# Attention scores from projected queries and keys, two heads in the two row halves of TensorE

**Profile.** One profiled execution on the slowest core, in us unless ns is written; L12 is line 12 of the kernel. 1 busy time (PEld: TensorE's weight loads), 2 busy tenths in 40 slices (PEclk: granted clock), 3 DMA queues, 4 the chain that ended last, 5 costly groups with the idle time before them and its releaser, 6 DMA issues.

```text
span 2315.5 us, 55153 instructions
## 1 busy us (share of the span) xinstructions
PE 2246.0 (97%) x17386; PEld 2069.5 (89%) x17387; DVE 1556.8 (67%) x5213; ACT 1381.2 (60%) x2926; POOL 709.6 (31%) x989
## 2 busy tenths in 40 slices
PE   8899999999999999999999999999999999999975
PEld 7798998989999999999999999999999999999974
DVE  5576767677766676666766766666666766776651
ACT  4465656565666666666666666666666666666643
POOL 3142424333232232322223232222332223233223
PEclk9899999999999999999999999999999999999986
DMA  3140403123000000000000000000000000000000
GB/s 105 48 121 21 142 13 111 56 72 98 7 7 7 7 5 7 7 7 7 7 7 7 7 7 7 4 5 7 7 7 7 7 7 7 7 7 7 3 4 5
DMA packets 53732, 56.51 MB, mean 24 GB/s; under 512 B 5841, under 2 KB 51633, under 8 KB 53553
## 3 DMA queue, kind: packets, MB, share of 16 engines
q1 hardware_dynamic: 44464, 43.26, 6.4%
q10 hardware_dynamic: 9216, 12.59, 1.8%
HBM read 51.63 MB, written 4.19 MB: 24 GB/s over the span
## 4 chain that ended last, share of the span: by engine, by line
PE 92%; issue 4%; POOL 2%; DVE 1%; ACT 1%; DMA 0%; POOLq 0%; SPq 0%; DVEq 0%; ACTq 0%
PE O L616 19%; PE G L561 5%; PE S L572 5%; PE F L842 5%; PE S L573 5%; PE S L583 5%; PE S L574 5%; PE F L845 5%; PE M L699 4%; PE Y L530 3%; PE Y L532 3%; PE Y L531 3%; PE S L530 2%; PE S L531 2%; PE S L532 2%
## 5 line engine op out<-in xcount | busy, mean ns | idle before, releaser
L1139 DVE TENSOR_REDUCE negm<-G 128x2 bf16<-128x512 f32 x512 | 351.7, 687 | 288.8 <-PE G L561 283.2
L616 PE MATMUL O<-V,Ex 128*128 128x129 f32 x4096 | 500.5, 275 | 0.1
L616 PEld LDWEIGHTS O<-V,Ex 128*128 128x128 f32 x4096 | 478.8, 192 | 0.3 <-issue 0.3
L913 ACT ACTIVATE Ex<-S 128x512 f32<-128x512 f32 x512 | 277.3, 593 | 196.5 <-PE S L583 195.9
L1151 DVE SCALAR_TENSOR_TENSOR acc<-O,rden,acc 128x128 f32<-128x128 f32 x960 | 292.7, 347 | 17.1
L899 ACT ACTIVATE yh<-Y 128x512 fp32r<-128x512 f32 x256 | 152.3, 595 | 153.2 <-PE Y L532 140.8
L444 POOL TENSOR_TENSOR a2l<-FF,a2h 128x512 fp32r<-128x512 f32 x128 | 162.7, 1283 | 228.5 <-ACT a2h L1078 223.9
L572 PE MATMUL S<-yh,xh 128*128 128x512 f32 x512 | 211.9, 414 | 0.0
L1055 ACT ACTIVATE FF<-F,sh 128x256 f32<-128x256 f32 x248 | 104.0, 471 | 175.4 <-PE F L845 175.0
L561 PE MATMUL G<-xh,yh 128*128 128x256 f32 x1024 | 207.9, 285 | 0.3 <-DVE negm L1139 0.3
L1133 DVE TENSOR_TENSOR yl<-Y,yh 128x512 fp32r<-128x512 f32 x256 | 175.9, 687 | 47.6 <-ACT yh L899 47.6
(11 more groups left out here) (275 smaller groups left out, 5771.2 us busy)
## 6 DMA issues: line engine op xcount, KB each, us to landing
wgu_in<-in_wgu SPq DMA_DIRECT2D x128, 192.0 KB, 2.3
wd_in<-in_wd ACTq DMA_DIRECT2D x64, 192.0 KB, 2.5
xT_in<-in_xT SPq DMA_DIRECT2D x32, 128.0 KB, 2.1
x_res<-in_x SPq DMA_DIRECT2D x32, 128.0 KB, 2.1
out<-yout SPq DMA_DIRECT2D x32, 128.0 KB, 1.8
stage_in<-in_h SPq DMA_DIRECT2D x8, 256.0 KB, 3.3
stage_in<-in_vo SPq DMA_DIRECT2D x4, 256.0 KB, 7.0
stage_in<-in_w SPq DMA_DIRECT2D x3, 256.0 KB, 2.7
```

Source lines behind the costliest of these rows:

```text
L616: ins = mm(O[j][:, tc * T:tc * T + D + 1], Ex[:, p % 2, uc, c:c + P], V[:, uc, h, :], start=(uc == 0), stop=(uc == TC - 1))
L913: act_do(Ex[:, p % 2, uc, :], S[uc][:], ACT.Exp, scale=SCALE).then_inc(ex_sb.sem, 1)
L1139: v.tensor_reduce(negm[:, p % 2, tc, :], G[:].rearrange("p (j u) -> p j u", j=2), AX.X, ALU.max, negate=True).then_inc(negm_sb.sem, 1)
```

**Timings so far.**

- time, median of 3 runs: 2316.93 us (2314.03 to 2318.4)
- span of the profiled execution: 2315.5 us
- TensorE products busy: 2246.0 us, 97%
- TensorE weight loads busy: 2069.5 us, 89%
- VectorE busy: 1556.8 us, 67%
- ScalarE busy: 1381.2 us, 60%
- GpSimd busy: 709.6 us, 31%
- share of TensorE in the chain that ended last: 92%

**Task.**

```python
xq = jnp.einsum('btd,hrd->bthr', x, Q)          # Q, K: 16 x 64 x 128
xk = jnp.einsum('bud,hrd->buhr', x, K)
scores = jnp.einsum('bthr,buhr->bthu', xq, xk) / sqrt(dim)
attn = jax.nn.softmax(scores, axis=3)
return jnp.einsum('bthu,bud,hde->bte', attn, x, VO)
```

**Modification.** A is no longer formed. Q and K are loaded as 128 x 2048 values, in which the 64 rows of the two heads of a pair stand beside each other; `y` projects the tokens to the queries and then to the keys of both heads, so that head j lies in partitions 64j to 64j + 63. `guard` and `scores` contract over these 64 partitions, alternating between the heads, with a bank for each head: Y and G for the guard, S0 and S1 for the scores. The guard of a pair is now issued in one piece, ahead of the previous pair's scores, and both row maxima stand in the scores position.

```diff
-        Ah, Al = sb("Ah", [P, H * D], F32R), sb("Al", [P, H * D], F32R)
+        QKh, QKl = sb("QKh", [P, 2 * H * R], F32R), sb("QKl", [P, 2 * H * R], F32R)
...
             def y(a, p):
 
                 wait(pe, yl_sb, a, p)
+                wait(pe, negm_sb, a, 2 * p - 1 if p else 0)
...
-                for j in range(2):
-                    w = slice((2 * p + j) * D, (2 * p + j + 1) * D)
-                    ins = three(Y[:, j * T:(j + 1) * T], Ah[:, w], Al[:, w], xh[:], xl[:])
+                for side in range(2):
+                    w = slice((2 * p + side) * P, (2 * p + side + 1) * P)
+                    ins = three(Y[:, side * T:(side + 1) * T], QKh[:, w], QKl[:, w], xh[:], xl[:])
                 ins.then_inc(y_ps.sem, 1)
 
-            def guard(a, p, tc):
-
-                wait(pe, yh_sb, a, p + 1)
-                wait(pe, negm_sb, a, 2 * p + tc)
-                for j in range(2):
-                    c = j * T + tc * P
-                    ins = mm(G[:, j * T:(j + 1) * T], yh[:, p % 2, c:c + P], xh[:], start=True, stop=True)
-                ins.then_inc(g_ps.sem, 1)
+            def queries(split, p, j, t):
+
+                return split[j * R:(j + 1) * R, p % 2, t]
+
+            def keys(split, p, j, u):
+
+                return split[j * R:(j + 1) * R, p % 2, slice(T + u.start, T + u.stop)]
+
+            every = slice(0, T)
+
+            def guard(a, p):
+
+                wait(pe, yl_sb, a, p + 1)
+                wait(pe, negm_sb, a, 2 * p)
+                for tc in range(TC):
+                    t = slice(tc * P, (tc + 1) * P)
+                    for j in range(2):
+                        ins = mm((Y, G)[j][:, tc * T:(tc + 1) * T], queries(yh, p, j, t), keys(yh, p, j, every),
+                                 start=(tc == 0), stop=(tc == TC - 1), skip_group_check=True)
+                        if tc == TC - 1:
+                            ins.then_inc(g_ps.sem, 1)
 
-            def scores(a, p, uc):
+            def scores(a, p):
...
-                u = slice(uc * P, (uc + 1) * P)
-                mm(S[uc][:], xh[:, u], yh[:, p % 2, :], start=True, stop=False)
-                mm(S[uc][:], xh[:, u], yl[:, p % 2, :], start=False, stop=False)
-                mm(S[uc][:], xl[:, u], yh[:, p % 2, :], start=False, stop=False)
...
+                for uc in range(TC):
+                    u = slice(uc * P, (uc + 1) * P)
+                    for k_half, q_half in ((yh, yh), (yl, yh), (yh, yl)):
+                        for j in range(2):
+                            mm(S[j][:, uc * T:(uc + 1) * T], keys(k_half, p, j, u), queries(q_half, p, j, every),
+                               start=(uc == 0 and k_half is yh and q_half is yh), stop=False, skip_group_check=True)
...
                     for n in range(4):
                         v_piece(a, n)
-                    guard(a, 0, 0)
-                    y(a, 1)
+                    guard(a, 0)
                     for n in range(4, 6):
                         v_piece(a, n)
-                    guard(a, 0, 1)
+                    y(a, 1)
                 elif part == "scores":
-                    scores(a, p, 0)
                     if p + 1 < HP:
-                        guard(a, p + 1, 0)
-                    scores(a, p, 1)
+                        guard(a, p + 1)
+                    scores(a, p)
                     minus_max(a, p, 0)
                     minus_max(a, p, 1)
                 elif part == "values":
                     if p + 2 < HP:
                         y(a, p + 2)
-                    if p + 1 < HP:
-                        guard(a, p + 1, 1)
...
-            def row_max(a, p, tc):
-                wait(dve, g_ps, a, 2 * p + tc + 1)
+            def row_max(a, p, j):
+                wait(dve, g_ps, a, 2 * p + j + 1)
                 wait(dve, s_ps, a, 2 * p - 2)
-                v.tensor_reduce(negm[:, p % 2, tc, :], G[:].rearrange("p (j u) -> p j u", j=2), AX.X, ALU.max,
+                v.tensor_reduce(negm[:, p % 2, j, :], (Y, G)[j][:].rearrange("p (c u) -> p c u", c=TC), AX.X, ALU.max,
                                 negate=True).then_inc(negm_sb.sem, 1)
...
                 elif part == "scores":
                     between()
                     if p + 1 < HP:
                         row_max(a, p + 1, 0)
+                        row_max(a, p + 1, 1)
                     if p == 2:
                         combine(a, 1)
                 elif part == "values":
                     between()
-                    if p + 1 < HP:
-                        row_max(a, p + 1, 1)
                     if p + 2 < HP and p != LATE:
                         y_low(a, p + 2)
```

More of the change, by code:

```diff
@@ L131, in build @@
     FX = KX * P // 4
-    R = A["q"].shape[0]
+    R = A["qk"].shape[1] // H // 2
     DH = A["w1"].shape[1]
@@ L136, in build @@
     TC = T // P
-    assert (T, D, H, E, FX, TC, HP, KB) == (256, 128, 16, 64, 96, 2, 8, 4)
+    assert (T, D, H, E, FX, TC, HP, KB, R) == (256, 128, 16, 64, 96, 2, 8, 4, 64)
     GROUPS = E // 4
@@ L159, in build @@
         Ex = sb("Ex", [P, 2, TC, 512])
-        negm = sb("negm", [P, 2, TC, 2], BF16)
+        negm = sb("negm", [P, 2, 2, TC], BF16)
         rden = sb("rden", [P, 2, TC])
@@ L313, in build @@
         const_sb, half_sb, ones_sb = sig("const_sb"), sig("half_sb"), sig("ones_sb")
-        small_ld, qk_ld = sig("small_ld"), sig("qk_ld")
+        small_ld = sig("small_ld")
+        qk_ld = [sig(f"qk_ld{i}") for i in range(4)]
         vo_ld = [sig(f"vo_ld{i}") for i in range(4)]
@@ L317, in build @@
         vo_split = sig("vo_split")
-        a_ps, ah_sb, al_sb = sig("a_ps"), sig("ah_sb"), sig("al_sb")
+        qkh_sb, qkl_sb = sig("qkh_sb"), sig("qkl_sb")
         split_hi, split_lo = sig("split_hi"), sig("split_lo")
-        q_in = Ex[0:R, :, :, :].rearrange("p a b c -> p (a b c)")
-        k_in = FF[0:R, 0:2, :].rearrange("p a b -> p (a b)")
+        qk_in = FF[:].rearrange("p a b -> p (a b)")[:, 0:2 * H * R]
         SMALL = [("s3", s3[:]), ("wsd", wsd[:]), ("wout", wout[:]), ("rw", rw[:]), ("s1", s1[:]), ("s2", s2[:]),
@@ L341, in _ @@
         def _(sp):
-            sp.dma_start(q_in, A["q"]).then_inc(qk_ld.sem, 16)
-            sp.dma_start(k_in, A["k"]).then_inc(qk_ld.sem, 16)
             sp.dma_start(xT_in[:], A["xT"][0]).then_inc(xT_ld.sem, 16)
+            for i in range(4):
+                w = slice(i * PIECE, (i + 1) * PIECE)
+                sp.dma_start(qk_in[:, w], A["qk"][:, w]).then_inc(qk_ld[i].sem, 16)
             sp.dma_start(x_res[:], A["x"][0].rearrange("(c p) d -> p c d", p=P)).then_inc(x_ld.sem, 16)
@@ L548, in y @@
                 if isinstance(a, int) and a == 0 and p % 2 == 0:
-                    pe.wait_ge(al_sb.sem, p // 2 + 1)
-                for j in range(2):
-                    w = slice((2 * p + j) * D, (2 * p + j + 1) * D)
-                    ins = three(Y[:, j * T:(j + 1) * T], Ah[:, w], Al[:, w], xh[:], xl[:])
+                    pe.wait_ge(qkl_sb.sem, p // 2 + 1)
+                for side in range(2):
+                    w = slice((2 * p + side) * P, (2 * p + side + 1) * P)
+                    ins = three(Y[:, side * T:(side + 1) * T], QKh[:, w], QKl[:, w], xh[:], xl[:])
@@ L566, in scores @@
+            def scores(a, p):
                 wait(pe, yl_sb, a, p + 1)
                 if p == 0:
-                    wait(pe, v_sb, a, 5 + uc)
+                    wait(pe, v_sb, a, 6)
                 else:
-                    wait(pe, ex_sb, a, 2 * p + uc - 1)
-                u = slice(uc * P, (uc + 1) * P)
-                mm(S[uc][:], xh[:, u], yh[:, p % 2, :], start=True, stop=False)
-                mm(S[uc][:], xh[:, u], yl[:, p % 2, :], start=False, stop=False)
-                mm(S[uc][:], xl[:, u], yh[:, p % 2, :], start=False, stop=False)
@@ L576, in minus_max @@
[L576 to L580, removed]
+                    wait(pe, ex_sb, a, 2 * p)
+                for uc in range(TC):
[4 more added lines that the diff above has]
+                               start=(uc == 0 and k_half is yh and q_half is yh), stop=False, skip_group_check=True)
@@ L581, in minus_max @@
+            def minus_max(a, p, j):
+                wait(pe, negm_sb, a, 2 * p + j + 1)
+                for uc in range(TC):
                     for tc in range(TC):
-                        c = j * T + tc * P
-                        ins = mm(S[uc][:, c:c + P], negm[:, p % 2, tc, j:j + 1].to_broadcast([P, P]), ident_bf[:],
-                                 start=False, stop=(j == 1 and tc == TC - 1))
+                        c = uc * T + tc * P
+                        ins = mm(S[j][:, c:c + P], negm[:, p % 2, j, tc:tc + 1].to_broadcast([P, P]), ident_bf[:],
+                                 start=False, stop=(uc == TC - 1 and tc == TC - 1), skip_group_check=True)
@@ L597, in v_piece @@
                     pe.wait_ge(vo_split.sem, nb + 1)
-                    if n >= 2:
-                        pe.wait_ge(al_sb.sem, n + 1)
```

(30 more changed lines are left out.)

**Forecast.** TensorE, busy for 97% of the span, bounds the kernel. Per sequence 7.0 - 1.4 - 5.5 = 0.1 us, taken as 1 us, 32 us in all: 2316.9 - 32 - 3, about 2282 us, range 2195 to 2375.

**Effect.** Faster: a run takes 0.76% less time than it did.

The changed kernel takes 2299.03 us (median of 4 runs, 2298.67 to 2299.58) against 2317.24 us for the kernel before (median of 4 runs): ratio 0.9924, 95% interval 0.991 to 0.9938, 18 us less. The profiled execution has a span of 2297.8 us.

A forecast was written before the change was run, and what follows sets the result against it.

The forecast's parts named there:

- where A is not formed: At the kernel's start: the 16 products that form A fall away, saving some 3 us.
- products of guard and scores: Guard and scores on TensorE: 1.88 us per pair of heads become about 1.0, saving 7 us per sequence.
- switches between halves and whole array: TensorE, twice per pair: an estimated 0.1 us each, less where it falls into a wait, 1.4 us per sequence.
- waits for yl, two places: TensorE's guard waits for yl: 1.5 us at each sequence's start, 1.2 us in the stretch shown.
- all other waits: TensorE: 0.9 us for yl over the other pairs, about 1.9 us for row maxima before projections, per sequence.
- as some waits overlap with each other: Waits of TensorE: for their overlap, the summed saving of 0.1 us per sequence was taken as 1 us.
- the halves would overlap: Guard and scores on TensorE: both row halves work at the same time, about 1.0 us per pair instead of 1.92.
- the next projection would wait 1.9 us for both row maxima: Short stages: both row maxima, 2 x 0.69 us, must read Y before the next projection, about 1.9 us per sequence.
- Without the overlap: Rival in guard and scores: nothing saved, some 3.5 us of waits per sequence remain, 2430 us; chance of slower 0.35.

**Why the direction was right and the size too large.**

The main cause of the measured 18 us: the products of the two heads run side by side in the row halves of TensorE, which is worth 5.0 us per sequence with the switching between halves and whole array already taken off, and the new order of the stages that this needed costs 4.4 us, 3.5 of them in waits of TensorE for VectorE: at two places for yl, the low half of the projection, and at one for coef, the experts' coefficients. The two were separated by a kernel with the change's order and all its products, but each over all 128 rows: a sequence took 64.77 us there, 60.33 before and 59.80 with the change. The 0.53 us that are left make 13.8 us over the 26 sequences whose stages are alike. Ahead of these 5.6 us are gained, 3.5 of them at the start, where A is not formed (the first subtraction of a row maximum starts at 22.1 instead of 25.6 us; some 3 us were forecast), and 1.7 us are lost behind them.

The prediction point by point, in us per sequence; "measured" is worked out from the distances of starts in the two traces.

| term | predicted | measured | from |
|---|---|---|---|
| products of guard and scores | -7.0 | -7.85 | 15.34 before; 8 pairs x 8 pairs of products x 0.117 = 7.49 after |
| switches between halves and whole array | +1.4 | +2.69 | 9.37 - 7.49 = 1.88 within guard and scores, and about 0.09 ahead of each of 9 stages |
| waits for yl, two places | +2.7 | +2.67 | position 0 (start of a sequence): 1.29 - 0.09; position 10 (values of the fifth pair): 1.56 - 0.09 |
| all other waits | +2.8 | +1.96 | the rest of the difference, of it 1.06 for coef |
| deducted, "as some waits overlap with each other" | -0.9 | | |
| sum | -1.0 | -0.53 | |

- That the halves would overlap was right: two products start together every 0.117 us.
- That the guard (the rough scores for the row maxima), put ahead of the scores, would wait for yl was right, with the size: the 1.2 us read off the old trace at position 10 became 1.47, and the 1.5 us expected at the start of a sequence 1.20.
- The step that failed is the price of the switches between half and whole array. They were put at 0.1 us twice per pair, 1.4 us per sequence, and no row of the kernel before shows that figure. The trace after shows three gaps of about 0.1 us in a stage of guard and scores, 2.69 us per sequence. These 1.3 us more would have turned the saving of 1.0 us that was forecast into a loss, had the products not brought 0.85 us more than expected. So 0.53 us were left, 18 us in all instead of 35. In the kernel with all products over 128 rows, four guards of a sequence show one of the three gaps too, with no switch in sight, so up to 0.4 of the 2.69 us may belong to something else; 2.3 would still be far from 1.4.
- That the next projection would wait 1.9 us for both row maxima was wrong: it waits for none that the traces show. Only the first row maximum reads bank Y, and that one ends in time. The 0.26 us ahead of the projection at position 7 are TensorE's own branch. The second row maximum did harm at another spot: on VectorE it now stands ahead of the chain that makes coef, which so falls beside a2l, a subtraction on GpSimd for the feed-forward block, and takes 1.25 us instead of 0.41, and the shared expert's product waits 1.06 us. Issuing 1.9 us of other products ahead of that one alone took the kernel to 2262.3 us, 37 us less; the same edit in the kernel before changed nothing (ratio 0.9997, 0.9987 to 1.0007).
- The 0.9 us deducted for waits that overlap with each other had no row behind them. All waits together came to 4.63 us, and 5.5 - 0.9 is 4.6; this agreement is luck, as the waits for row maxima never came and the one for coef was not foreseen.
- Without the overlap the prediction had some 3.5 us of waits per sequence left over; with all products over 128 rows it was 4.4 us more than before.
- The wait for yl at position 10 is the largest in the profile and yet worth little by itself: making yl ahead of the exponentials gave 7 us instead of the 28 us expected, as the scores then waited for the exponentials and the next guard for the next yl. With both edits the changed kernel took 2253.3 us.

Two errors, 1.3 and 0.85 us, are both larger than the 0.53 us that were measured, and they point in opposite ways; that the direction came out right owes something to this.

What stays open: what the switches alone cost was read from the trace, not tried by a run; neither was a2l at another place on GpSimd, nor another order at position 0, where the guard waits 1.2 us for yl.

**What to carry to other kernels.**

When the busiest engine gets a tenth faster in one stage, list for each wait in its program what released it before and by how much it was early; a wait that was never seen in the profile (coef here) may be the first to show. Look too at what the other engines run beside it after the shift: coef took three times as long beside GpSimd. A long wait is worth its length only if the engine that ends it has slack behind it: test it by an exchange in the order, and test that exchange in the old kernel too. If large terms nearly cancel, each needs a row of its own, and a price without one (the switches here) can outweigh the whole result; forecast near zero then, with a range as wide as the errors of the terms.

**What the runs showed of the hardware.**

- Two products of 64 rows and 256 columns, in the two row halves and with a bank each, start 0.004 us apart (median) and take the 0.117 us of one, weight loads included.
- Going from whole-array products to half-array ones and back shows as gaps of about 0.2 us between starts instead of 0.117, one ahead of the guard, one behind its first pair of products, one ahead of the next whole-array product. With the products over all rows, a guard that did not wait showed 0.12 us throughout, while one that had waited for yl showed 0.22 us behind its first product, so that gap alone does not tell a switch. The Trainium skill, "TensorEngine Tiling (Array Packing)", section "Tiling Modes", says that changing the tiling mode drains TensorE. The trace agrees in so far as each change shows a gap; it does not show what TensorE does in it.
- Issued one head after the other, products of the second half start before earlier ones of the first: the guard's program order Y, Y, G, G ran as Y with G and again Y with G, and in the scores three of six products found a partner. The Trainium skill, "TensorE: Matmul & The Clock Gate", Part 3, section "The mechanism", has matrix products start strictly in program order; this trace shows otherwise for products in different row halves.
- A VectorE instruction that makes coef (TENSOR_SCALAR, 128x64 f32) takes 0.25 us, and 1.07 us where it starts 0.24 us behind the start of GpSimd's a2l of 1.26 us; it then ends 0.05 us after a2l. The row maximum and yl beside the same a2l kept their 0.68 us in the kernel before.
- TensorE's branch on a flag takes 1.4 us of control instructions. It cost nothing before, where its end lay 0.75 us ahead of the next product, and 0.26 us per sequence after, where the products queued in front of it are fewer.
